# Count table: the key one-hots of four node tiles made on Pool, node features loaded later

### What does this kernel compute?

```python
edge_index = jnp.stack([src, dst])                    # 53125 edges, dst sorted; 3125 nodes, 96 features
def hop(h):                                           # norm = deg^-1/2[src] * deg^-1/2[dst]
    return segment_sum(norm[:, None] * h[src], dst)
x = layernorm(x + hop(hop(x)))                        # with self loops
x = layernorm(x + two_edge_convolutions(x))           # segment_max of messages
x = layernorm(x + sixteen_hops_with_teleport(x))
x = layernorm(x + two_gcn_convolutions(x))
```

### What does the change do?

In tiles 5, 10, 15 and 20 VectorE writes only `low`. Pool writes the `hot` of those tiles into `hot_p`, an array that lies in `conv_rows`: a copy of the tile's keys to FP32, then 25 operations of 125 x 126, each comparing the lane numbers with the key of one window. Pool begins such a tile when its keys are there and TensorE has finished the Pool tile before it; TensorE waits for both halves. As `conv_rows` also holds `x`, the load of `x` now waits until TensorE has finished tile 20; the load of the further window comes behind it in SyncE's program.

```diff
@@ -43,6 +43,7 @@
 PAD = 2000.0
 TURN_AT = (1, 4, 5, 6)
 DIGIT_AT = 8
+POOL_HOT = (5, 10, 15, 20)
 STEPS_AT = 9
 ATW = N + 3
 BLK = 4
@@ -255,6 +256,15 @@
         low_f, hot_f = sb("low_f", [WIN, 128], F16), sb("hot_f", [WIN, P], F16)
         digit_f, tile_f = sb("digit_f", [WIN, 2 * P - W], F16), sb("tile_f", [WIN, 2 * T - 1], F16)
 
+        hot_p = c["conv_rows"][0:WIN, :, :].rearrange("p t f -> p (t f)")[:, 0:S * HOT].rearrange("p (s k) -> p s k", k=HOT)
+        key_p = sb("key_p", [WIN, S])
+        s_hot_p, s_key_p = sem("b_hot_p"), sem("b_key_p")
+
+        def is_equal(eng, one_hot, width, k, t):
+            return eng.tensor_tensor(one_hot.rearrange("p s (h k) -> p s h k", k=2),
+                                     lane[0:WIN, 0:width].rearrange("p (o h k) -> p o h k", o=1, k=2).to_broadcast([WIN, S, width // 2, 2]),
+                                     keys[:, k, t * S:(t + 1) * S, :].unsqueeze(2).to_broadcast([WIN, S, width // 2, 2]), ALU.is_equal)
+
         loops, y, e, root = (keys_flat[:, k * 2 * T:(k + 1) * 2 * T].bitcast(F32) for k in range(4))
 
         ring = st.enter_context(nc.psum_tensor("count_ps", [128, RB, BANK], F32))
@@ -320,6 +330,7 @@
                     sp.dma_start(c["start_d"].rearrange("o (g q) -> (o q) g", q=Q), begin[:, :]).then_inc(s_put, 16)
                 sp.wait_ge(s_put, 16)
                 sp.dma_start(start[:, 0:NW], c["start_d"][:, 0:NW]).then_inc(s_got, 16)
+                sp.wait_ge(s_pe, pe_done(S * (POOL_HOT[-1] + 1) - 1))
                 sp.dma_start(xs[:, :, :], node_view(x)).then_inc(s_x, 16)
                 sp.wait_ge(s_ceil, 6)
 
@@ -370,6 +381,15 @@
                         pool.wait_ge(s_padded, 16)
                     window(g)
                 pool.sem_inc(s_asked, 1)
+                for k, t in enumerate(POOL_HOT):
+                    pool.wait_ge(s_keys, (t * S + S - 1) // Q + 1)
+                    if k:
+                        pool.wait_ge(s_pe, pe_done(S * (POOL_HOT[k - 1] + 1) - 1))
+                    pool.tensor_copy(key_p[:, :], keys[:, 1, t * S:(t + 1) * S, 0]).then_inc(s_key_p, 1)
+                    pool.wait_ge(s_key_p, k + 1)
+                    for s in range(S):
+                        last = pool.tensor_scalar(hot_p[:, s, :], lane[0:WIN, 0:HOT], key_p[:, s:s + 1], None, ALU.is_equal)
+                    last.then_inc(s_hot_p, 1)
                 pool.wait_ge(s_ceil, 6)
 
                 def on_window(r, t, j, n, m):
@@ -472,12 +492,14 @@
                 turn(0)
                 for t in range(T):
                     pe.wait_ge(s_hot, t + 1)
+                    if t in POOL_HOT:
+                        pe.wait_ge(s_hot_p, POOL_HOT.index(t) + 1)
                     for s in range(S):
                         n = t * S + s
                         m, w = divmod(n, BW)
                         if w == 0 and m >= RB:
                             pe.wait_ge(s_flush, m - RB + 1)
-                        last = pe.matmul(ring[:, m % RB, w * P:(w + 1) * P], low[:, t % 2, s, :], hot[:, t % 2, s, 0:P],
+                        last = pe.matmul(ring[:, m % RB, w * P:(w + 1) * P], low[:, t % 2, s, :], (hot_p if t in POOL_HOT else hot[:, t % 2, :, :])[:, s, 0:P],
                                          start=(w == 0), stop=False, skip_group_check=True)
                         if w == BW - 1 or n == NW - 1:
                             last = own(m)
@@ -585,11 +607,9 @@
                         v.wait_ge(s_keys, (t * S + S - 1) // Q + 1)
                     if t >= 2:
                         v.wait_ge(s_pe, pe_done(S * (t - 1) - 1))
-                    ks = slice(t * S, (t + 1) * S)
-                    for k, one_hot, width in ((0, low, 128), (1, hot, HOT)):
-                        last = v.tensor_tensor(one_hot[:, t % 2, :, :].rearrange("p s (h k) -> p s h k", k=2),
-                                               lane[0:WIN, 0:width].rearrange("p (o h k) -> p o h k", o=1, k=2).to_broadcast([WIN, S, width // 2, 2]),
-                                               keys[:, k, ks, :].unsqueeze(2).to_broadcast([WIN, S, width // 2, 2]), ALU.is_equal)
+                    last = is_equal(v, low[:, t % 2, :, :], 128, 0, t)
+                    if t not in POOL_HOT:
+                        last = is_equal(v, hot[:, t % 2, :, :], HOT, 1, t)
                     last.then_inc(s_hot, 1)
                     if t == DIGIT_AT:
                         v.wait_ge(s_keys, GN)
```

### What did one profiled run look like?

One profiled execution on the slowest core, in us unless ns is written; L12 is line 12 of the kernel. 1 busy time (PEld: TensorE's weight loads), 2 busy tenths in 40 slices (PEclk: granted clock), 3 DMA queues, 4 the chain that ended last, 5 costly groups with the idle time before them and its releaser, 6 DMA issues. The chain is left out here.

```text
span 2061.8 us, 57846 instructions
## 1 busy us (share of the span) xinstructions
PE 1954.5 (95%) x23792; PEld 1911.4 (93%) x23792; DVE 1278.6 (62%) x3489; ACT 671.3 (33%) x1919; POOL 732.5 (36%) x757
## 2 busy tenths in 40 slices
PE   4589899999998999999989999999999999999998
PEld 3579899999997899999989999999999999999978
DVE  8955588888884788888875444444444444445545
ACT  6843412222222222222223333333333333334334
POOL 2467377777775677777770000000000000000000
PEclk9999999999998999999999999999999999999999
DMA  3045456666665566666660000000000000000001
GB/s 84 1 122 147 133 139 167 169 175 165 174 170 136 143 170 175 165 178 166 172 165 2 2 2 2 1 2 2 2 2 2 2 2 2 1 2 2 2 2 25
DMA packets 153148, 163.61 MB, mean 79 GB/s; under 512 B 43697, under 2 KB 141612, under 8 KB 152885
## 3 DMA queue, kind: packets, MB, share of 16 engines
q1 hardware_dynamic: 100493, 83.89, 15.0%
q0 software_dynamic: 20464, 32.18, 8.3%
q10 hardware_dynamic: 31928, 43.84, 5.9%
HBM read 100.90 MB, written 58.89 MB: 78 GB/s over the span
## 5 line engine op out<-in xcount | busy, mean ns | idle before, releaser
L1381 POOL DMA_INDIRECT conv_rows<-messages,idx_all x572 | 558.4, 976 | 220.3 <-issue 148.4
L1431 PE MATMUL c_taken<-rows,conv_hot 125*128 125x192 f16 x6500 | 573.1, 247 | 0.8 <-DVE conv_hot L1498 0.7
L1431 PEld LDWEIGHTS c_taken<-rows,conv_hot 125*128 125x128 f16 x6500 | 537.1, 98 | 1.8 <-DVE conv_hot L1498 1.4
L1671 PE MATMUL l_ps<-rows,counts 125*128 125x192 f16 x5625 | 466.2, 246 | 4.0 <-DVE rows L1750 4.0
L1671 PEld LDWEIGHTS l_ps<-rows,counts 125*128 125x128 f16 x5625 | 464.0, 98 | 4.5 <-DVE rows L1750 4.5
L1498 DVE TENSOR_SCALAR conv_hot<-head_offset_srcs 125x640 f16<-125x640 f16 x1300 | 381.3, 349 | 95.9 <-PE c_taken L1431 83.5
L1671 PE MATMUL l_ps<-conv_rows,counts 125*128 125x192 f16 x5000 | 413.8, 246 | 0.0
L1671 PEld LDWEIGHTS l_ps<-conv_rows,counts 125*128 125x128 f16 x5000 | 412.6, 98 | 0.0
L1779 DVE SCALAR_TENSOR_TENSOR l_uf<-l_ps,l_cf,l_wide 125x96 f32<-125x96 f32 x400 | 126.9, 317 | 328.4 <-ACT l_wide L1717 328.3
L1508 DVE TENSOR_TENSOR_SCAN c_scanned<-c_mask,c_scanned,c_msg 96x512 f32<-96x512 bf16 x208 | 265.1, 1274 | 35.6 <-PE c_msg L1420 25.6
L1717 ACT ACTIVATE l_wide<-l_ps,l_cl 125x96 f32<-125x96 f32 x400 | 136.3, 341 | 302.5 <-PE l_ps L1671 295.9
(11 more groups left out here) (295 smaller groups left out, 1791.4 us busy)
## 6 DMA issues: line engine op xcount, KB each, us to landing
running_max<-c_back ACTq DMA_DIRECT2D x208, 192.0 KB
c_attr<-attr_halves SPq DMA_DIRECT2D x412, 64.0 KB
c_mask<-segment_mask SPq DMA_DIRECT2D x206, 96.0 KB
conv_rows<-messages,idx_all POOLq DMA_INDIRECT x572
head_srcs<-sources SPq DMA_DIRECT2D x50, 160.0 KB
l0a_raw<-in_ea_t SPq DMA_DIRECT2D x50, 132.8 KB
attr_halves<-l0a_hi SPq DMA_DIRECT2D x50, 66.4 KB, 2.0
attr_halves<-l0a_lo SPq DMA_DIRECT2D x50, 66.4 KB, 2.2
```

What stands on the lines that cost most here:

```text
L1381: pool.indirect_dma_start(out=gat[:, i % 2, j, :], out_offset=None, in_=c["y_d"], in_offset=bass.IndirectOffsetOnAxis(ap=idx_all[:, i * IT ...
L1431: return pe.matmul(acc[:, (NB * i + j // 2) % ACCS, j % 2 * (2 * F):(j % 2 + 1) * (2 * F)], hot[:, slot + k, j * ET:(j + 1) * ET], y[:, t, :],
L1671: return pe.matmul(ps[:, (hop * T + t) % HB, 0:2 * F], at[:, k, t * P:t * P + 128], u[hop % 2][:, k, :], start=(k == 0), stop=(k == T - 1) ...
```

### How fast was the old version?

| what | before |
|---|---|
| median of 3 runs | 2061.47 us (2057.82 to 2063.21) |
| profiled execution: time, span | 2063.59 us, 2061.8 us |
| TensorE, VectorE, ScalarE, Pool busy over the span | 95%, 62%, 33%, 36% |
| the one-hots of the 25 tiles on VectorE | 23.55 to 111.49 us |
| 60 to 80 us: VectorE, ScalarE, TensorE busy | 20.00, 16.60, 11.30 us |
| load of `x`: issued; traffic near 100 GB/s up to | 25.55 us; about 41 us |
| first product of the hops | 123.39 us |

### What was predicted before the run?

The prediction took VectorE to bound the table stage, with TensorE waiting for it. Its terms, 71 - 4 + 5 - 6.9 = 65 us, added to 2061.5 gave about 2127 us, range 2103 to 2140 us.

### Did it help?

Run time went up by 3.0%.

| what | before | after |
|---|---|---|
| median | 2061.15 us (8 runs) | 2122.62 us (8 runs) |
| ratio to before, 95% interval | | 1.0301 [1.0283, 1.0318] |
| profiled execution: time, span | 2063.59, 2061.8 us | 2118.74, 2116.9 us |
| the one-hots on VectorE, first start to last end | 20.10 to 111.49 us | 19.92 to 169.19 us |
| last one-hot to the addition of the further window | 4.98 us | 8.01 us |

The kernel is 3% slower: 61.5 us by the medians. (The stage began at 20.10 us before: the 23.55 us in the table ahead is where its second tile begins.) In the traces the hops begin 60.8 us later and nearly all of it arises in the table stage. Timeline of Pool after the change, the answer to the earlier trace rows: start, duration, instruction with its count, then idle before.

A forecast was written before the change was run, and what follows sets the result against it.

The forecast's parts named there:

- The lock-out: Table stage: Pool makes no progress while VectorE streams its one-hots, read from one Pool operation that lasted 29.70 us.
- The pause for each Pool tile: Table stage: VectorE waits for Pool's 15.7 us and TensorE's tile, about 17.7 us per Pool tile, 71 us in four.
- Minus 4 us for Pool operations during the digit operation and the small ones: VectorE between tiles 8 and 14: its slow digit operation and small ones may let a few Pool operations in, 4 us off.
- The load of x and the further window behind it: End of the table stage: the further window's load stands behind that of x, about 5 us more.
- The saving: VectorE's one-hot chain: leaving out four `hot` operations takes off 4 x 1.73 = 6.9 us.
- Nothing behind the stage absorbs it: After the table stage: the hops need the whole table, so the whole 65 us reaches the kernel's time.
- The other side: Table stage: Pool works beside VectorE, its 15.7 us fit between turns, only 6.9 us savings remain, 2055 us; faster: 6%.

### Why was the prediction right, and where its terms were off?

The main cause of the 61.5 us is that Pool makes almost no progress while VectorE streams operations that read both their operands in SBUF. Its 25 operations for a tile are therefore done mostly in a pause of VectorE, and the pause is one that VectorE and TensorE spend waiting for Pool: four pauses, 62.45 us together. In a trial kernel VectorE read one operand from PSUM instead, an operation still taking about 1.8 us but filling only 13 of the 25 windows. With Pool's work and all the waits as they were it took 2067.45 us in place of 2122.62. Its table is not the right one; it shows only what Pool does beside such operations.

- *The lock-out.* The prediction read it from one row of the kernel before: a Pool operation of one column that lasted 29.70 us and ended with VectorE's last one-hot. This held in the main, though "no progress" says a little too much. With 100 such Pool operations that nobody waits for added to the kernel before, 10 were done within the 92.3 us of VectorE's stream, one ended together with it and 89 ran in the 53 us behind it, and the kernel was 53 us slower. The Trainium skill, page "SBUF — State Buffer", section "SBUF: two separate sides", says that VectorE and GpSimd (Pool) share a port pair under an exclusive lock, and that a VectorE operation takes it in a 2-port perf mode, and also with two SBUF inputs, the latter only against a GpSimd operation that reads SBUF. The traces agree that two SBUF inputs are enough: VectorE's one large operation on digits at tile 8, 3125 elements in 3.41 us, held Pool up by 3.5 us in the trial kernel, while its operations as slow for each element with one input in PSUM (1664 elements in 1.88 us) did not. By the same section of the Trainium skill whoever starts first has the pair for the whole instruction; measured was more than one instruction's wait: one Pool operation stayed out for 55.4 us, over 30 VectorE one-hots and the small operations between them.
- *The pause for each Pool tile*, predicted as 15.7 us of Pool and about 2 us of TensorE, 17.7 in all. Measured: 17.36, 13.91, 15.64 and 15.54, on average 15.6 us. Pool's part is 10.7 to 14.2 us, since an operation takes 0.57 to 0.58 us and not 0.61, and since the copy of the keys and none, six, three and three operations were done before the pauses. TensorE's part is 3.0 us, where the tile took 1.65 before and the prediction had about 2: after the pause it runs at a granted clock of 0.50, its level of 1.2 GHz.
- *Minus 4 us for Pool operations during the digit operation and the small ones.* This step was mis-founded. The digit operation reads two operands in SBUF too and keeps Pool out like the others: one Pool operation lasted 5.17 us across it and the one-hot behind it. The first pause behind it was shorter than the next two by about 1.7 us, three operations; one of them ran in a short wait of VectorE and one beside a small reduction. The other gains came at single changes from one VectorE one-hot to the next. That the pauses together came within 4.4 us of the forecast is in part luck: the 12 operations and four copies done ahead of them, about 8.5 us of Pool's work with a copy at the prediction's 0.4 us, were more than the 4 us taken off, and TensorE's slower tiles, 1 us each, made up for part of that.
- *The load of x and the further window behind it*, predicted at 5 us. The end of the stage grew by 3.0 us: VectorE's last one-hot ended at 169.19 us, the window came 4.3 us later, and from there to the addition it took 3.7 us, where 5.0 passed before. With the late load alone put into the kernel before it grew by 1.5 us and the time did not measurably change (ratio 1.0010 [0.9993, 1.0027]).
- *The saving*, 6.9 us for four operations left out: this is what four starts at 1.73 us give, and it was not measured for itself.
- *Nothing behind the stage absorbs it.* The hops began 60.8 us later and the medians differ by 61.5 us.
- *The other side*, Pool working beside VectorE and 2055 us, did not happen. Even without the lock-out 2055 us looks too hopeful: the kernel with the operand in PSUM was 0.34% slower than the one before. VectorE's pauses were 7.7 us there, more than the 6.9 us saved; the largest, 5.78 us, was at tile 5, as Pool got its keys at 32.2 us and needed 14.6 us for the copy and the one-hots, with TensorE's tile, 3.2 us, behind them.

The sum was 65 us and the measured difference 61.5: the pauses were set too high by 4.4 us (66.8 against 62.45, after the 4 us taken off) and the end by 2, and small waits and late starts gave back 2.5.

### What carries over to other kernels?

Before work is moved from VectorE to Pool to run beside it, look for a Pool instruction in the trace that overlaps the VectorE stream and see how long it lasts for its size: one column that takes 29.7 us says that the two hardly overlap. Lead time and wide spacing between Pool's turns don't help, since nearly all of Pool's work is done when VectorE stops: with one Pool tile in place of four, and 37 us of lead, its pause was still 16.8 us. What let Pool run was a VectorE operation with one operand in PSUM, but it had a price here: 1664 elements in 1.88 us against 3200 in 1.82, about twice the time for each element. No run had a correct kernel of that kind, so in this stage, where VectorE is the busiest engine, keeping the work on VectorE is what the runs support. And if the pauses fall ahead of TensorE work, the work behind them runs at the lower clock as well.

### What did the runs show of the hardware?

- A Pool operation of 125 x 126 takes 0.57 to 0.58 us, start to start, alone or beside VectorE operations with one operand in PSUM, and up to 55.4 us beside a stream with both operands in SBUF.
- The lock-out is not even. In the kernel before with 100 Pool operations added, one Pool operation came through for every two VectorE operations (3.54 us) from 21 to 53 us, and then none from 58.2 to 113.1 us, though most of both stretches is the same stream of one-hots. Which gap Pool can use was not settled.
- Where a Pool operation came through there, the VectorE operation at that point took 1.90 us and not 1.82: VectorE lost 0.08 us to an operation of 0.58 us.
- TensorE's granted clock was 0.53 over 13.4 us of its first pause and 0.50 over the 3.0 us of work behind it, against 1.00 for the same tile before, which took 1.65 us.
